# A transformer block on one core: two PSUM banks lent to the score rings until the experts start, exponentials taken by key tile, query and key operands built in halves of the heads, a last step in halves, and new places for the work of every engine

**Trace summary.** The page is one execution under the profiler, slowest core; times in us unless marked ns, Lnnn a source line. Parts: engine busy times, 40 slices in busy tenths (PEclk is TensorE's granted clock), DMA queues, the critical chain, the costliest instruction groups (busy, mean ns, idle before and its releaser), DMA issues.

```text
span 991.0 us, 15808 instructions
## 1 busy us (share of the span) xinstructions
PE 875.2 (88%) x5928; PEld 424.8 (43%) x5928; DVE 673.8 (68%) x1315; ACT 614.9 (62%) x1033; POOL 387.3 (39%) x325
## 2 busy tenths in 40 slices
PE   5478876889989898999989998999989998998897
PEld 3222123224544454444544454444544454455564
DVE  6686676467678777678678777777767778834332
ACT  3246444575767576876777576767578667773443
POOL 4423023122442534344433444344425233454445
PEclk9758789799999999999999999999999999999999
DMA  6804600371032611371133411271135310320230
GB/s 242 171 0 97 107 1 11 55 167 59 2 93 75 140 48 54 55 177 70 44 55 135 76 48 64 46 197 49 55 54 129 97 44 1 115 96 18 81 118 22
DMA packets 50413, 78.37 MB, mean 79 GB/s; under 512 B 8216, under 2 KB 44568, under 8 KB 46240
## 3 DMA queue, kind: packets, MB, share of 16 engines
q1 hardware_dynamic: 50336, 77.36, 29.9%
HBM read 64.31 MB, written 12.89 MB: 78 GB/s over the span
## 4 chain that ended last, share of the span: by engine, by line
PE 48%; DVE 15%; DMA 11%; ACT 10%; issue 6%; POOL 5%; SPq 4%; POOLq 0%; ACTq 0%; DVEq 0%
PE down_bank L889 13%; PE scalar_bank L758 11%; DMA k_aug<-k_parts 8%; PE vector_bank L821 7%; PE vector_bank L803 6%; PE vector_bank L758 4%; PE scalar_bank L803 4%; DVE q_aug L720 4%; DVE gelu L702 3%; ACT f_ring L535 3%; DVE neg_max L715 3%; POOL z_lo L475 3%; ACT probs L558 3%; DVE rows L600 3%; SPq L408 2%
## 5 line engine op out<-in xcount | busy, mean ns | idle before, releaser
L715 DVE TENSOR_REDUCE neg_max<-vector_bank 128x1 f16<-128x512 f32 x512 | 325.5, 686 | 105.6 <-PE vector_bank L803 104.3
L558 ACT ACTIVATE probs<-scalar_bank 128x512 f32<-128x512 f32 x512 | 277.0, 600 | 188.4 <-PE scalar_bank L803 178.7
L517 POOL TENSOR_TENSOR act_lo<-gelu,act_hi 128x512 f16<-128x512 f32 x144 | 185.7, 1312 | 171.9 <-ACT act_hi L549 162.4
L702 DVE TENSOR_TENSOR gelu<-gelu,gates 128x512 f32<-128x512 f32 x128 | 117.3, 929 | 86.5 <-ACT gelu L583 85.9
L803 PE MATMUL vector_bank<-k_aug,q_aug 64*128 64x512 f16 x512 | 130.1, 414 | 44.5 <-DMA k_aug<-k_parts 28.9
L889 PE MATMUL down_bank<-down_hi,act_hi 128*128 128x256 f16 x576 | 159.1, 276 | 2.1 <-POOL act_lo L517 1.7
L889 PE MATMUL down_bank<-down_hi,act_lo 128*128 128x256 f16 x576 | 157.7, 274 | 0.0
L889 PE MATMUL down_bank<-down_lo,act_hi 128*128 128x256 f16 x576 | 157.7, 274 | 0.0
L803 PE MATMUL scalar_bank<-q_aug,k_aug 64*128 64x512 f16 x512 | 119.4, 400 | 20.3 <-DVE q_aug L720 9.0
L549 ACT ACTIVATE act_hi<-gelu 128x512 f16<-128x512 f32 x128 | 80.4, 628 | 78.9 <-DVE gelu L702 73.4
L821 PE MATMUL vector_bank<-probs,v_aug 128*32 128x512 f32 x1024 | 124.1, 615 | 0.2 <-ACT probs L558 0.2
(11 more groups left out here) (120 smaller groups left out, 1086.1 us busy)
## 6 DMA issues: line engine op xcount, KB each, us to landing
gates<-gates_by_expert SPq DMA_DIRECT2D x32, 1024.0 KB, 4.8
q_aug<-q_parts SPq DMA_DIRECT2D x48, 128.0 KB, 4.7
k_aug<-k_parts SPq DMA_DIRECT2D x48, 128.0 KB, 9.5
x_pre<-in_x SPq DMA_DIRECT2D x8, 512.0 KB, 6.0
x_post<-in_x SPq DMA_DIRECT2D x8, 512.0 KB, 3.8
out<-x_post SPq DMA_DIRECT2D x8, 512.0 KB, 10.0
gates<-in_w_up SPq DMA_DIRECT2D x4, 576.0 KB, 11.0
gates<-in_w_down SPq DMA_DIRECT2D x4, 576.0 KB, 5.7
```

The lines of the kernel that those rows point to most:

```text
L517: pool.tensor_tensor(act[1][:, c, :], gelu[:, n % NGELU, :], act[0][:, c, :], ALU.subtract).then_inc(s_elo, 1)
L558: scalar.activation(probs[:, n % U, :], src[:], ACT.Exp, scale=SCALE).then_inc(taken[kind], 1)
L702: dve.tensor_tensor(g, g, gates[:, (n - NSH) % 8, :], ALU.mult).then_inc(s_gated, 1)
L715: dve.tensor_reduce(neg_max[:, (u // 2) % TT, at:at + 1], src[:], AX.X, ALU.max, negate=True).then_inc(done, 1)
```

**Timings so far.**

| | us |
|---|---|
| median of 3 runs | 997.27 |
| lowest and highest | 994.63, 997.33 |
| the profiled execution | 992.75 |
| its span (first to last instruction) | 991.0 |
| TensorE (PE) matmuls busy in the span | 875.2 (88%) |
| VectorE (DVE) busy | 673.8 (68%) |
| ScalarE (ACT) busy | 614.9 (62%) |
| GpSimd (POOL) busy | 387.3 (39%) |

**Computes.**

```python
mod = (silu(c) @ wmod).reshape(8, 6, 1, 256)
sa, ca, ga, sb, cb, gb = (mod[:, k] for k in range(6))
ga = (2 * (ga >= 0) - 1) * maximum(abs(ga), 0.25)           # gb likewise
h = layernorm(x) * (1 + ca) + sa
q, k, v = (split_heads(h @ w + b) for w, b in ...)           # 16 heads of 16
o = softmax(q @ k.T / 4) @ v                                 # 512 x 512 scores a head
x = x + ga * (merge(o) @ wo + bo)
h = layernorm(x) * (1 + cb) + sb
gate = the 4 largest of softmax(h @ router_w.T), other places 0
act = gelu(up(h)) * gate                                     # 18 experts of 128; the 2 shared ones have no gate
x = x + gb * sum_over_experts(down(act))
```

**Modification.** Seven things in one diff. (1) The two banks of the experts' sums join the two rings, one each, from the first score tile to the first expert. (2) The exponentials of a group go key tile by key tile over its four heads, and each value product waits for its own key tile alone. (3) Queries and keys of the heads 0 to 7 are projected, stored and loaded first, those of the heads 8 to 15 after, each half with its own semaphore. (4) The modulation of all samples stays in SBUF instead of going through DRAM. (5) The copy of the transposed maxima moves from VectorE to ScalarE for two groups of four in every sample, and for all groups of sample 0, with the copy of the attention output there. (6) The last step of a sample (`final`) and the store of the output go by halves of the tokens; for the last sample VectorE does both operations, and the last four experts' down products run by halves of the tokens. (7) Every item gets a place in its slot as a number, from tables (one for each slot of four with experts, one for light slots, one for those after the last scores); the list is sorted by them. The tables run on for some 60 lines. No item of the name `warm` is in the list.

```diff
+FIRST, LIGHT = -1, 6
+BESIDE = {("stats1", 0): (-6, 14.77), ("rows1", 0): (-5, 6.46), ("x_pre", 0): (-6, 0.91), ("h1T", 0): (-4, 0.1),
...
+HEAD = [("x_pre", 0, 1), ("h1T", 0, 0), ("h1T", 1, 0), ("qk", 0, 0), ("qk_out", 0, 0), ("qk", 1, 0), ("qk_out", 1, 0), ("no_max", 0, 0),
+        ("qk", 2, 0), ("qk_in", 0, 0), ("qk_in", 1, 0), ("qk_out", 2, 0), ("qk", 3, 0), ("qk_out", 3, 0),
+        ("qk_in", 2, 0), ("qk_in", 3, 0), ("v", 0, 0), ("v", 1, 0), ("wsplit", 0, 0), ("wsplit", 1, 0), ("wsplit", 2, 0),
+        ("stats1", 0, 1), ("rows1", 0, 1),
+        ("mods", 0, 0), ("stage", 3, 0), ("stage", 4, 0), ("stage", 5, 0)]
+SPLITS = [(0, 3), (0, 7), (0, 11), (2, 11), (3, 9)]
+LEAD = {"light": (12, 4, 6), "full": (0, 0, 2)}
...
+TURN_BY_SCALAR = (0, 1)
+PLACES = [MOST, SECOND, THIRD, LAST, LIGHTLY, AFTER]
+
+def by_scalar(item):
+
+    kind, n, b = item
+    return kind in ("maxT", "oraw") and b == 0 or kind == "maxT" and n in TURN_BY_SCALAR
+
+def downs_before_final(n, b):
+
+    return NEX * TT if n else NEX * TT - (2 if b < B - 1 else 2 * (NEX - SETS[3]))
...
+def slot(g, put):
+
+    at = PLACES[4 if g < LIGHT else 5 if g >= NG else g % G]
+    before = lead(g - 1) if g > FIRST else (0, 0, 0)
+    done, _, begun = before
+    maxima, exps = pairs(group("max", g + 1)[done:]), pairs(group("exp", g)[begun:])
+    ahead, early = pairs(group("max", g + 2)[:lead(g)[0]]), pairs(group("exp", g + 1)[:lead(g)[2]])
+    turn = [("maxT", (g + 1) % G, (g + 1) // G)] if 0 <= g + 1 < NG else []
     ups = [(c, b) for b in range(B) for k in range(4) if 4 * b + 6 + k == g for c in range(SETS[k], SETS[k + 1])]
...
+    downs = [(c, b) for b in range(B) for k in range(4) if 4 * b + 7 + k == g for c in range(SETS[k], SETS[k + 1])]
+    if g < LIGHT:
+        cut = len(ahead) - lead(g)[1] // 2
+        for k, items in enumerate(maxima + [turn] * len(turn) + ahead[:cut]):
+            put(at["max"][8 * k // (len(maxima) + len(turn) + cut)] + .01 * k, *items)
+        ahead = ahead[cut:]
+    else:
+        for k, items in enumerate(maxima):
+            put(at["max"][8 - len(maxima) + k], *items)
+        put(at["turn"][0], *turn)
+    for k, items in enumerate(exps):
+        put(at["exp"][8 * k // len(exps)] + .01 * k, *items)
+    for k, (c, b) in enumerate(downs):
+        for t in range(TT):
+            apart = 50 * (t // 2) if b == B - 1 and c >= SETS[3] else 0
+            put(at["down"][k] + .8 * t + apart, ("down", TT * c + t, b))
+    for k, (c, b) in enumerate(ups):
+        put(at["up"][k], ("up", c, b))
+        put(at["gated"][k], ("gated", c, b))
+        put(at["hi"][k], ("act_hi", c, b))
+    for k, items in enumerate(early):
+        put(at["early"][k], *items)
+    for k, items in enumerate(ahead):
+        put(at["ahead"][k], *items)
     if 0 <= g < NG:
-        out.append(("oraw", g % G, g // G))
-    out += sum(early + ahead, [])
-    return out
+        for kc in range(TT):
+            put(at["pv"][kc], ("pv", g % G * TT + kc, g // G))
+        put(at["oraw"][0], ("oraw", g % G, g // G))
 
 
...
+def ring(kinds, banks, lent=0):
+
+    found, order, held, user = {}, list(range(banks)), [], {banks: ("setup", banks, 0)}
     for item in PLAN:
         values = kinds is V_KINDS and item[0] == "pv" and item[1] % TT == 0
+        if lent and item == ("max", 0, 0):
+            order.insert(0, banks)
+        if lent and item == ("up", 0, 0):
+            order.remove(banks)
...
+def rings():
+
+    banks, lent = {}, []
+    for kinds, number in ((V_KINDS, NV), (R_KINDS, NRB)):
+        found, last = ring(kinds, number, 1)
+        banks.update(found)
+        lent.append(last)
+    return banks, lent, ring(F_KINDS, 2)[0]
+
+RINGS, LAST_LENT, F_RING = rings()
 
 
...
+        mods = sb("mods", [P, B, 8])
...
+        def qk_part(part, n, b):
+
+            return act[part][:, n, :] if b == 0 and n >= 2 else qk[part][:, n % 2, :]
...
-            return (RB if item[0] in R_KINDS else VB)[RINGS[item][0]]
+            return (RB + DB[1:] if item[0] in R_KINDS else VB + DB[:1])[RINGS[item][0]]
+
+        def wait_taken(eng, user):
+
+            if user:
+                kind, n, b = user
+                if kind == "setup":
+                    eng.wait_ge(s_setup_v, 5)
+                elif kind == "pv":
+                    wait(eng, taken["pv"], G, b, n // TT + 1)
+                elif kind != "warm":
+                    wait(eng, taken[kind], PER[kind], b, n + 1)
...
                 elif kind == "qk_out":
-                    if n == 0:
-                        wait(sp, s_aug, 16 * 14, b, 0)
+                    wait(sp, s_aug[n // 2], AUG[n // 2], b, 0)
                     wait(sp, s_qklo, 4, b, n + 1)
                     for part in range(2):
-                        sp.dma_start((q_d, k_d)[n // 2][part, n % 2], qk[part][:, n % 2, :]).then_inc(s_qkst[n % 2], 16)
+                        sp.dma_start((q_d, k_d)[n % 2][part, n // 2], qk_part(part, n, b)).then_inc(s_qkst[n % 2], 16)
                 elif kind == "qk_in":
-                    t, odd = divmod(n, 2)
-                    if odd == 0:
-                        for m in range(2):
-                            wait(sp, s_qkst[m], 64, b, 32 * (t + 1))
-                    if n == 0:
-                        wait(sp, made["exp"], 64, b - 1, 0)
-                        wait(sp, made["max"], 64, b - 1, 0)
-                    for row, part in ((0, 0), (16, t == 0), (48, t)):
-                        src = (q_d, k_d)[t][int(part)].rearrange("c (p two d) t -> two d (c p) t", two=2, d=DH)[odd]
-                        at = 64 * odd + row
-                        sp.dma_start((qa, ka)[t][at:at + DH, :, :], src).then_inc(s_aug, 16)
+                    m, t = divmod(n, 2)
+                    if b < 2 and n == 0:
+                        sp.wait_ge(s_aug0, 2)
+                        sp.wait_ge(s_aug1, 2 + 2 * TT)
+                    wait(sp, s_qkst[t], 64, b, 32 * (m + 1))
+                    wait(sp, made["exp"], 64, b - 1, 0)
+                    wait(sp, made["max"], 64, b - 1, 0)
+                    for odd in range(2):
+                        for row, part in ((0, 0), (16, t == 0), (48, t)):
+                            src = (q_d, k_d)[t][int(part), m].rearrange("(p two d) t -> two d p t", two=2, d=DH)[odd]
+                            at = 64 * odd + row
+                            sp.dma_start((qa, ka)[t][at:at + DH, 4 * m:4 * m + 4, :], src).then_inc(s_aug[m], 16)
                 elif kind == "no_max":
+                    if b < 2:
+                        sp.wait_ge(s_aug0, 2)
+                        sp.wait_ge(s_aug1, 2 + 2 * TT)
+                    wait(sp, made["exp"], 64, b - 1, 0)
                     for odd in range(2):
                         at = 64 * odd + 32
-                        sp.dma_start(qa[at:at + 1, :, :], qa[at + 1:at + 2, :, :]).then_inc(s_aug, 16)
+                        sp.dma_start(qa[at:at + 1, :, :], qa[at + 1:at + 2, :, :]).then_inc(s_aug[0], 16)
...
-                    sp.dma_start(out[b].rearrange("(t p) d -> p t d", t=TT), x_post2[b % 2][:]).then_inc(s_out, 16)
+                    wait(sp, s_sum, 2, b, n + 1)
+                    sp.dma_start(out[b].rearrange("(t p) d -> p t d", t=TT)[:, 2 * n:2 * n + 2, :],
+                                 x_post2[b % 2][:, 2 * n:2 * n + 2, :]).then_inc(s_out, 16)
...
-                elif kind == "final":
-                    for m in range(2):
-                        wait(pool, s_fin, 2, b, m + 1)
-                        xs = x_post[:, 2 * m:2 * m + 2, :]
-                        pool.tensor_tensor(xs, xs, rows[:, 2 * m:2 * m + 2, :], ALU.add).then_inc(s_sum, 1)
+                elif kind == "final" and b < B - 1:
+                    wait(pool, s_fin, 2, b, n + 1)
+                    xs = x_post[:, 2 * n:2 * n + 2, :]
+                    pool.tensor_tensor(xs, xs, rows[:, 2 * n:2 * n + 2, :], ALU.add).then_inc(s_sum, 1)
...
+                if kind == "oraw" and by_scalar(item):
+                    wait(scalar, made["oT"], 4, b, 0)
+                    wait(scalar, made["pv"], G * TT, b, TT * (n + 1))
+                    scalar.activation(o_raw[:, n, :], bank(("pv", n * TT, b))[:], ACT.Copy).then_inc(taken["pv"], 1)
+                elif kind == "maxT" and by_scalar(item):
+                    wait(scalar, made["maxT"], 4, b, n + 1)
+                    for j in range(GH):
+                        at = 32 + 64 * (j % 2)
+                        ins = scalar.activation(q_aug[b % 2][at:at + 1, 2 * n + j // 2, :],
+                                                bank(item)[:].bitcast(F16)[32 * j:32 * j + 1, 0:S], ACT.Copy)
+                    ins.then_inc(taken["maxT"], 1)
...
-                    g, kc = n // U, (n % U // 2) % TT
-                    if n % 2 == 0:
+                    g, kc = n // U, n % U // GH
+                    if n % GH == 0:
                         wait(scalar, made["pv"], G * TT, b, (g - 1) * TT + kc + 1)
...
```

(100 more changed lines are left out.)

148 lines of the change are left out of this document (77 added, 71 removed), and 21 rows, old and new, of tables (BESIDE, MOVED).

**Forecast.** The prediction took TensorE to bound the middle, with its work unchanged, so only idle time, slow-clock time and the two ends could shrink. Its terms, 7 + 8 + 6 + 6 = 27 us, gave 970 us, range 950 to 988.

**Effect.** Run time went down by 3.7%.

The changed kernel takes 959.3 us (median of 4 runs, 956.58 to 961.51) against 996.05 us for the kernel before (median of 4 runs); the ratio is 0.9626 (95% interval 0.9594 to 0.9657), 36.8 us less.

A forecast was written before the change was run, and what follows sets the result against it.

The forecast's parts named there:

- The start: Up to the first score tile: loading half the bytes after two of four projections puts it at about 38 us, 7 us less.
- The light slots: Early slots: lent banks and ScalarE copies let TensorE run ahead of VectorE, denser work lifts the clock sooner; 8 us less.
- The middle: Over 600 us: shorter waits for maxima's copies, value products by key tile and new places fill idle gaps; 6 us less.
- The end: Last stretch: spread ups hide most gaps behind GpSimd's `act_lo` pairs, a half-sized last step on VectorE helps; 6 us less.
- The prediction's strongest case against itself: Middle: ScalarE's copies behind exponentials and misplaced items lose 26 us, giving about 1,002 us; slower by over 0.3%: chance 0.07.

**Why the time fell, and what the prediction had right and wrong.**

**The main cause.** Queries and keys made, stored and loaded by halves of the heads, together with two more PSUM banks for the score tiles while they are idle. These two alone, put into the kernel before, gave a ratio of 0.9671 (0.9638 to 0.9705) against 0.9626 (0.9594 to 0.9657) for the whole change. The banks alone gave 0.9918 (0.9887 to 0.9948), so the path by halves adds some 2.5% on top of them. In the trace of the kernel before TensorE waits 28.9 us in 8 waits for the key load; after the change one wait of 5.1 us is left, and with the two parts alone none. There the lead over the kernel before grows in steps of 2.8 to 1.5 us, one in each of the later samples, where the kernel before waits 2.7 to 1.4 us for its keys. Most of the path's worth seems to be that all operands land sooner, and not that a half can be used alone: with all mechanisms and the order of before, making the first score tile wait for both halves again cost only 0.85% (0.9738 against 0.9653). The path by halves was not run without the banks; everything except the banks and the new places gave 0.9774 (0.9726 to 0.9822).

**The start (forecast 7 us for a score tile at about 38 us instead of 44.8).** The first score tile ran at 35.5 us, but the first reduction at 40.2 us instead of 45.5: 5.3 us. The operands came 9.3 us sooner, and VectorE's setup then set the time. The mechanism was right, the term a little too large, because the engine that takes the tile was not asked for.

**The light slots (forecast 8 us).** This term was sized wrong by a factor of three. From the first maximum to the eighth copy of attention output the changed kernel gained 24.8 us (30.1 less 5.3). The prediction named the banks and the copies on ScalarE, and not the load of sample 1: in the kernel before a wait of 2.3 us for it stands at 111 us, but with the banks alone TensorE gets there sooner and waits 5.2 us, and the banks bring 0.8% in all. Only with the load out of the way too does their lead last. The prediction also expected earlier, denser work to lift the clock, and it did. TensorE's work from its first score tile to the fourth copy, and from there to the eighth, in the kernel before:

```profile
44.80:146.70 101.90, 83.07 (x368) 20.61 (x368) 73.15 (x132) 50.43 (x87) 23.04 (x15) 0.71 0.29 64
146.70:250.60 103.90, 85.73 (x519) 34.59 (x518) 63.47 (x140) 59.08 (x104) 31.43 (x28) 0.89 0.30 70
```

and after the change:

```profile
35.50:128.10 92.60, 71.64 (x364) 19.43 (x365) 61.54 (x117) 62.87 (x111) 24.28 (x17) 0.74 0.27 85
128.10:220.50 92.40, 82.41 (x522) 33.66 (x519) 62.91 (x135) 64.32 (x113) 29.70 (x26) 0.93 0.27 77
```

The stretch shrank by 20.8 us with nearly the same matmuls (885 and 884 in the trace). TensorE's idle time fell by 6 us (37 to 31), its busy time by 15 us (169 to 154), so shorter matmuls are the larger part. By the mean clocks TensorE stood some 21 us less at half the clock, worth about 10 us if it was busy in them (an estimate from the rows above, not tested by a run). The Trainium skill ("TensorE: Matmul & The Clock Gate", section "What's actually happening") names two levels, 1.2 and 2.4 GHz, set by how busy the array has lately been, and the clock records here show only these two.

**The middle (forecast 6 us gained).** The sign was wrong: from the eighth to the last copy the changed kernel lost 4.6 us of its lead. Three things are in this number.

First, a gain that the prediction didn't name. The waits for the key load in this stretch went, and the kernel before with the banks and the path by halves alone gained 10.2 us here.

Second, the prediction held that the waits for the copies of the maxima shrink when ScalarE shares them. With all mechanisms and the order of before they were 8.1 us from 250 to 850 us, against 9.0 before, and waits for a gelu grew from 2.3 to 7.9 us. That kernel gained 5.9 us in the middle, and 10.2 us with the copies back on VectorE.

Third, the new places lose time. TensorE stands up to 3.3 us before a score tile, until ScalarE's gelu has read the bank that it takes. ScalarE is not too full at these times; it waits as well, and the chain leads back to a load of the experts' gates. Rows of 571 to 583 us in the changed kernel (start us, us, engine, what, and in brackets the idle time before it):

```profile
571.96 0.43 SPq L463 DMA_DIRECT2D q_parts<-qk_lo  x1
572.93 0.45 SPq L497 DMA_DIRECT2D gates<-gates_by_expert  x1
580.37 1.29 DVE L788 TENSOR_TENSOR gelu<-gelu,gates 128x512 f32<-128x512 f32 x2 [6.96 <-DMA gates<-gates_by_expert]
581.15 0.63 ACT L616 ACTIVATE act_hi<-gelu 128x512 f16<-128x512 f32 x1 [3.18 <-DVE gelu L788]
582.32 0.61 PE L895 MATMUL scalar_bank<-q_aug,k_aug 64*128 64x512 f16 x1 [3.26 <-ACT gelu L664]
```

The load of the gates was issued at 572.93 us, right behind the store of the next sample's queries, for which SyncE had waited until GpSimd had made their low part at 571.5 us. VectorE then waited 6.96 us for the gates, ScalarE 3.18 us for VectorE, TensorE 3.26 us for ScalarE. The waits of 2.9 us at 356 us and 3.3 us at 471 us have the same chain. VectorE's waits for the gates from 250 to 850 us in the changed kernel:

```profile
DVE gelu L788 <- DMA gates<-gates_by_expert: 20.5, 3, 7.0
```

The kernel before has none in this stretch, nor has the changed kernel with the order of before. So the trace points at a place in SyncE's list; no run moved it. TensorE's busy us, clock and transfers around the last of the three waits:

```profile
564.00:573.90 9.90, 9.81 (x70) 1.00 0.09 30
574.00:581.00 7.00, 5.06 (x28) 1.00 0.47 165
581.00:588.00 7.00, 5.68 (x29) 0.51 0.00 0
```

After 9.81 busy of 9.90 us come a wait and 7 us at half the clock with 29 matmuls, where the 9.90 us before held 70. From 276 to 615 us the changed kernel needed 338.5 us at a mean clock of 0.97 for work that took the kernel before 328.6 us, and the changed kernel with the order of before 323.6 us, both at 1.00. From there to the last copy, without such a fall, the changed kernel took 249.4 us, the kernel before 252.6 us and the banks with the path by halves alone 249.3 us. The prediction's strongest case against itself was misplaced items and a ScalarE too full; the first came true in part, the second did not show in these waits. That a wait is what let the clock fall was not tested by a run; the rows show only that they stand together.

**The end (forecast 6 us).** From the last copy to the end 5.8 us were gained, but mostly not where the prediction had them. It took GpSimd's two pairs of 3.00 us in the chain that ended last for waits of TensorE, and TensorE was busy 23.89 of 24.20 us around them. The time without matmuls after the last one fell from 6.8 to 4.0 us, TensorE's waits before it by 1.7 us (8.9 to 7.2, waits of over 0.25 us), and its busy time by 0.7 us. With the order of before the same stretch took 100.1 us of 101.1: the time after the last matmul fell there too, to 4.8 us, but the waits did not. So the last step by halves on VectorE is worth some 2 us, and the rest came with the new places.

**The sum.** Forecast 970 us, measured 959.3 us, within the range of 950 to 988 and below its middle. The terms against the profiles, where 31.3 us were gained: 7 against 5.3, 8 against 24.8, 6 against a loss of 4.6, 6 against 5.8. One term three times too small outweighed the one with the wrong sign, and the term for the end came out for another reason than the one given. That the sum lies this near is luck in part.

**The parts that did not matter, or cannot be told.** The new places as a whole: with the order of before 961.1 us, ratio 0.9653 (0.9624 to 0.9683), overlapping 0.9626; their gain at the end and their loss in the middle nearly cancel. The key tile order of the exponentials: undone, 0.9648 (0.961 to 0.9687), overlapping too. The copies on ScalarE: undone in the new places 0.9711, undone in the order of before 0.9621 where 0.9653 stood with them. So they paid only in the new places, which are laid out for them, and the kernel with neither (957.36 us) is as fast as the whole change. The modulation kept in SBUF was not tried by itself.

**Banks and order hang together.** Taking the lent banks away costs 2.4% with the new places and 1.2% with the order of before. A cost measured by taking one part out of a list placed around it holds the price of the misfit as well: read alone, the 22.6 us that their removal cost would have named the banks as the main cause, and the banks alone brought 0.8%.

The Trainium skill ("Perfetto Trace Analysis", section "DMA Optimizations") says that splitting transfers may let some start sooner where the DMA engines are mostly idle. The traces agree: the engines were busy 29.9% of the span before, and the key load went from 48 transfers of 128 KB with a median of 9.5 us to landing to 96 of 64 KB with 2.5 us. The split and the new order of the transfers came together, and no run parts them. Its section "Matmul Optimizations" asks to use all eight PSUM banks; here the two idle ones were worth 0.8% alone.

**What to carry to other kernels.**

Look for the waits that come once per outer step (here one load of keys per sample, 28.9 us in 8 waits): each is small, but a faster stretch ahead of it only makes it longer (2.3 us became 5.2 us at the second sample), so it has to go before buffers can pay. Size a change by the whole stretch that it sets free, clock included, and ask of each start which engine takes the work next. Judge one part by adding it alone as well as by taking it out, since a schedule made for the whole charges its misfit to whatever is removed, and after placing work anew look at the granted clock slice by slice. Follow a wait back through every engine that stood idle: a score tile that waited for ScalarE's gelu was waiting, by the trace, for a load that stood behind a store in SyncE's list. And ask whether an engine was idle while a piece of the chain ran, before that piece is counted as time to win.

**What the runs showed of the hardware.**

In a middle that was at clock 1.00 before, waits of 2.9 and 3.3 us stand beside stretches at half the clock (0.51 from 581 to 588 us). The changed kernel and the three variants run with the new places all show such stretches between 350 and 650 us. The length of a wait does not tell it alone. In the kernel before a wait of 2.7 us ends at 335 us, and the clock is 1.00 from 332 to 344 us. With the new places and no lent banks a wait of 3.0 us ends at 601 us, and it is 1.00 from 590 to 620 us. With the banks alone a wait of 2.5 us ends at 328 us, and it is 0.50 from 328 to 331 us. In the changed kernel it is 0.52 from 424 to 427 us with no wait longer than 1.8 us near. With the order of before and all mechanisms the longest wait from 250 to 850 us is 0.9 us, and the clock is 1.00 from 250 to 900 us. A schedule that keeps TensorE busier on the whole but has a few long gaps (198.34 of 200 us from 600 to 800 us, and waits of 3.3 us elsewhere) was thus no faster than one whose gaps are all short.

ScalarE copies one row of 512 halves in 0.59 us where VectorE takes 0.42 us.
